# Layer norm roots moved from VectorE to GpSimd, and a scatter stage that runs a pair ahead, in a two-layer graph kernel

### What does this kernel compute?

```python
# layer 0
xn = layernorm(x)
x = x + gcn_residual(xn, edges, w) + linear_attention(xn)       # gathers and sums over edges
x = x + moe(layernorm(x))                                       # 8 experts, all computed, 2 weighted
# layer 1
xn = layernorm(x)
g = relu(segment_sum(w[:, None] * (xn @ W.T)[src], dst) + bias)
q = phi(xn @ Wq + bq); k = phi(xn @ Wk + bk); v = xn @ Wv + bv
a = xn + (q @ (k.T @ v) / (q @ sum(k))) @ Wo + bo               # by heads
a = layernorm(a) * g1 + b1                                      # variance + 1e-5, inverse root
a = layernorm(a + relu(a @ W1 + c1) @ W2 + c2) * g2 + b2        # the same again
x = x + g + a
x = x + slice_attention(layernorm(x))
```

### Which lines change?

In fin0 the records and places have four buffers. The first three pairs' records are loaded ahead of the weights, and later ones two pairs ahead. The scatters of pair i now wait for TensorE's progress in pair i - 1, and those of pair 0 for nothing but the records. In sum1 the twelve VectorE instructions are removed; GpSimd computes each inverse root with two instructions, an addition of 1e-5 and a power of -0.5, ahead of its gather group 3 (second norm of the supertile before) and of group 7 (first norm).

```diff
-        rec = sb("rec", [LANES, 2, RPP, 3], I32)
-        pos = sb("pos", [LANES, 2, RPP], I32)
+        rec = sb("rec", [LANES, 4, RPP, 3], I32)
+        pos = sb("pos", [LANES, 4, RPP], I32)
...
+        def by_fours(eng, run):
+
+            run(0, 0, 0)
+            with eng.Fori(0, (NP - 2) // 4) as m:
+                for q in range(1, 5):
+                    run(m * 4 + q, q % 4, m + q // 4)
+            run(NP - 1, (NP - 1) % 4, (NP - 1) // 4)
...
+            def load_records(i, ring):
+                eng.dma_start(rec[0:P, ring, :, :], k.rec_d[:, bass.ds(i * RPP, RPP), :]).then_inc(rec_in[ring], 16)
+                eng.dma_start(pos[0:P, ring, :], k.pos_d[:, bass.ds(i * RPP, RPP)]).then_inc(rec_in[ring], 16)
+
+            eng.wait_ge(spare_lanes, 5)
+            for i in range(3):
+                load_records(i, i)
...
-            def run(i, n, turn, front=True, moe=True, back=True):
-                f, b = (i + 1 if moe else i), i - 1
+            def run(i, ring, front=True, moe=True, back=True, records=True):
+                f, b, n = (i + 1 if moe else i), i - 1, ring % 2
                 if front:
                     for j in range(TE):
                         if moe:
 
                             eng.wait_ge(S.h_chain, f * 8 - 1 + j)
                         eng.dma_start(x[:, j, :], k.x[bass.ds(f * (P * TE) + j * P, P), :]).then_inc(x_in[j], 16)
-                if moe:
-
-                    if not isinstance(i, int) or i > 0:
-                        eng.wait_ge(S.share_done, i)
-                    else:
-                        eng.wait_ge(spare_lanes, 3)
-                    eng.dma_start(rec[0:P, n, :, :], k.rec_d[:, bass.ds(i * RPP, RPP), :]).then_inc(rec_in[n], 16)
-                    eng.dma_start(pos[0:P, n, :], k.pos_d[:, bass.ds(i * RPP, RPP)]).then_inc(rec_in[n], 16)
+                if moe and records:
+
+                    eng.wait_ge(S.share_done, i)
+                    load_records(i + 2, (ring + 2) % 4)
...
-            pipeline(eng, run)
+            run(0, 0, moe=False, back=False)
+            run(0, 0, back=False, records=False)
+            with eng.Fori(0, (NP - 6) // 4) as m:
+                for q in range(1, 5):
+                    run(m * 4 + q, q % 4)
+            for i in range(NP - 5, NP - 1):
+                run(i, i % 4, records=(i + 2 < NP))
+            run(NP - 1, (NP - 1) % 4, front=False, records=False)
+            run(NP, NP % 4, front=False, moe=False)
...
             eng.memset(rec[:, :, :, :], 0).then_inc(spare_lanes, 1)
-            for n in range(2):
-                eng.iota(pos[:, n, :], [[LANES - P, RPP]], base=P * k.ROWS + n * RPP * (LANES - P) - P,
+            for ring in range(4):
+                eng.iota(pos[:, ring, :], [[LANES - P, RPP]], base=P * k.ROWS + ring % 2 * RPP * (LANES - P) - P,
                          channel_multiplier=1).then_inc(spare_lanes, 1)
             eng.sem_inc(S.share_done, 1)
 
-            def run(i, n, turn, front=True, moe=True, back=True):
-                if not moe:
-                    return
-                eng.wait_ge(rec_in[n], turn * 32 + 32)
+            def run(i, ring, turn):
+                n = ring % 2
+                eng.wait_ge(rec_in[ring], turn * 32 + 32)
                 eng.nop(nofuse=True)
                 for group in range(NE):
-                    if group:
-                        eng.wait_ge(S.up_done, i * 16 + group * 2)
+                    if not isinstance(i, int) or i > 0:
+                        eng.wait_ge(S.up_done, (i - 1) * 16 + group * 2 + 1)
                         eng.nop(nofuse=True)
                     for r in range(group * RPP // NE, (group + 1) * RPP // NE):
                         eng.indirect_dma_start(
-                            out=k.sorted_recs, out_offset=bass.IndirectOffsetOnAxis(ap=pos[:, n, r:r + 1], axis=0),
-                            in_=rec[:, n, r, :], in_offset=None).then_inc(scattered[n], 16)
+                            out=k.sorted_recs, out_offset=bass.IndirectOffsetOnAxis(ap=pos[:, ring, r:r + 1], axis=0),
+                            in_=rec[:, ring, r, :], in_offset=None).then_inc(scattered[n], 16)
                     if group == 1 and (not isinstance(i, int) or i > 0):
 
-                        eng.wait_ge(scattered[1 - n], (turn + n) * (16 * RPP))
+                        eng.wait_ge(scattered[1 - n], (turn * 2 + (ring + 1) // 2) * (16 * RPP))
                         eng.sem_inc(S.share_done, 1)
 
-            pipeline(eng, run)
+            by_fours(eng, run)
...
+            eng.memset(neg_half[:], -0.5).then_inc(S.power_ready, 1)
...
+            eng.wait_ge(S.power_ready, 1)
+
+            def rstd(which, i):
+
+                eng.wait_ge(mv_ready[which], i + 1)
+                eng.nop(nofuse=True)
+                eng.tensor_scalar(ve[:, which, :], mv[:, which, :, 1], LN_EPS, None, ALU.add).then_inc(rs_steps[which], 1)
+                eng.wait_ge(rs_steps[which], i + 1)
+                eng.nop(nofuse=True)
+                eng.tensor_tensor(rs[:, which, :], ve[:, which, :], neg_half[:], ALU.pow).then_inc(rs_ready[which], 1)
+
             def run(i):
+                first = isinstance(i, int)
                 for half in range(2):
                     for g in range(half * GRPS // 2, (half + 1) * GRPS // 2):
+                        if g == 3 and not first:
+                            rstd(1, i - 1)
+                        if g == 7:
+                            rstd(0, i)
                         agg.gather_group(i, half, g)
 
             supertiles(eng, run)
+            rstd(1, k.NSUP - 1)
...
-            def inverse_root(which, i, first, last):
-
-                v, a, r = ve[:, which, :], root[:, which, :], rs[:, which, :]
-                for step in range(first, last):
-                    if step == 0:
-                        eng.wait_ge(mv_ready[which], i + 1)
-                        eng.nop(nofuse=True)
-                        ins = eng.tensor_scalar(v, mv[:, which, :, 1], LN_EPS, None, ALU.add)
-                    else:
-                        eng.wait_ge(rs_steps[which], i * 11 + step)
-                        if step == 1:
-                            ins = eng.tensor_scalar(a.bitcast(I32), v.bitcast(I32), 1, None, ALU.logical_shift_right)
-                        elif step == 2:
-                            ins = eng.tensor_scalar(r.bitcast(I32), a.bitcast(I32), -1.0, ROOT_SEED, ALU.mult, ALU.add)
-                        elif step % 3 == 0:
-                            ins = eng.scalar_tensor_tensor(out=a, in0=r, scalar=-0.5, in1=r, op0=ALU.mult, op1=ALU.mult)
-                        elif step % 3 == 1:
-                            ins = eng.tensor_tensor(a, a, v, ALU.mult)
-                        else:
-                            ins = eng.scalar_tensor_tensor(out=r, in0=a, scalar=1.5, in1=r, op0=ALU.add, op1=ALU.mult)
-                    ins.then_inc(rs_ready[which] if step == 11 else rs_steps[which], 1)
...
-                    if h < 2 and not isinstance(i, int):
-                        inverse_root(1, i - 1, 4 + h * 4, 8 + h * 4)
...
                     elif h == 7 or h == 8:
                         add_attention(i, h - 7)
-                        if h == 8:
-                            inverse_root(0, i, 0, 4)
-                    elif h == 9:
-                        inverse_root(0, i, 4, 8)
-                    if h == 10:
-                        inverse_root(0, i, 8, 12)
-                    if h in (10, 11, 14):
+                    elif h in (10, 11, 14):
...
-                    elif h == 23:
-                        inverse_root(1, i, 0, 4)
 
             supertiles(eng, run)
-            inverse_root(1, k.NSUP - 1, 4, 12)
```

More of the change, by code:

```diff
@@ L36 @@
 LN_EPS = 1e-5
-ROOT_SEED = 1597463007.0
 class Shared:
@@ L1334, in finish_layer0 @@
         LN_X2, LN_H, LN_MIX, LN_X1 = range(4)
+        ROOT_SEED = 1597463007.0
         B2_AFTER = 4
@@ L1341, in finish_layer0 @@
         x_in = [sem(f"x_in{j}") for j in range(TE)]
-        rec_in = [sem(f"rec_in{n}") for n in range(2)]
+        rec_in = [sem(f"rec_in{n}") for n in range(4)]
         scattered = [sem(f"scattered{n}") for n in range(2)]
@@ L2151, in sum_layer1 @@
         beta = [sb(f"beta{n}", [P, D]) for n in range(2)]
-        root = sb("roots", [P, 2, TS])
+        neg_half = sb("neg_half", [P, TS])
         xn = sb("xn", [P, TS, D])
@@ L2169, in sum_layer1 @@
         w_in, x_in, stored = (sem(n) for n in ("w_in", "x_in", "stored"))
-        names = ("consts", "T1_done", "T1_kept", "q_done", "q_below", "q_kept", "q_exp", "phi_ready",
+        names = ("consts", "power_ready", "T1_done", "T1_kept", "q_done", "q_below", "q_kept", "q_exp", "phi_ready",
                  "den_done", "z_chain", "z_spread", "rows_ready", "phin_ready", "attn_done", "y_added", "y1_steps", "T2_done",
@@ L2173, in sum_layer1 @@
         S = Shared()
-        (S.consts, S.T1_done, S.T1_kept, S.q_done, S.q_below, S.q_kept, S.q_exp, S.phi_ready,
```

(1 more changed line is left out.)

### Where does the old version spend its time?

One profiled execution on the slowest core, in us unless ns is written; L12 is line 12 of the kernel. 1 busy time (PEld: TensorE's weight loads), 2 busy tenths in 40 slices (PEclk: granted clock), 3 DMA queues, 4 the chain that ended last, 5 costly groups with the idle time before them and its releaser, 6 DMA issues. The chain is left out here.

```text
span 8800.1 us, 141639 instructions
## 1 busy us (share of the span) xinstructions
PE 7083.7 (80%) x33929; PEld 5349.3 (61%) x33929; DVE 6391.5 (73%) x22399; ACT 1746.0 (20%) x3475; POOL 5528.3 (63%) x5831
## 2 busy tenths in 40 slices
PE   4856676666667699999999985888888888888989
PEld 3644555545545477777777763555665555565658
DVE  5767877777777688888888864666666666667974
ACT  1120000000000044444444430111111111112211
POOL 3226777777777577777777775666666666660002
PEclk7667888888888799999999996888888888888989
DMA  1014333333333300000000003333333333333437
GB/s 53 30 58 121 108 108 111 108 110 108 108 111 107 91 22 21 21 20 21 21 21 21 21 17 86 103 105 105 101 103 102 100 104 103 103 100 96 126 103 217
DMA packets 451207, 724.78 MB, mean 82 GB/s; under 512 B 144672, under 2 KB 304613, under 8 KB 450193
## 3 DMA queue, kind: packets, MB, share of 16 engines
q0 software_dynamic: 235408, 493.09, 19.8%
q1 hardware_dynamic: 215180, 224.92, 8.7%
q10 hardware_dynamic: 130, 2.55, 0.1%
HBM read 611.64 MB, written 108.50 MB: 82 GB/s over the span
## 5 line engine op out<-in xcount | busy, mean ns | idle before, releaser
L879 POOL DMA_INDIRECT sum_gathered<-table,sum_idx x3600 | 3495.7, 971 | 1361.0 <-issue 1040.8
L943 PE MATMUL sum_agg_res<-sum_gathered,sum_lay 125*125 125x256 f32 x7200 | 2263.6, 454 | 972.5 <-DVE sum_lay L909 425.6
L943 PEld LDWEIGHTS sum_agg_res<-sum_gathered,sum_lay 125*125 125x125 f32 x7200 | 1473.0, 219 | 1520.8 <-DVE all_sums L928 1142.4
L928 DVE TENSOR_TENSOR all_sums<-all_sums,sum_agg_res 125x256 f32 x3600 | 1509.9, 419 | 904.4 <-PE sum_agg_res L943 735.9
L1453 POOL DMA_INDIRECT sorted_recs<-fin_rec,fin_pos x1700 | 1727.8, 1016 | 572.2 <-issue 499.3
L909 DVE TENSOR_SCALAR sum_lay<-all_lane,sum_dloc_now,sum_w_now 125x125 f32<-125x125 f32 x3612 | 1292.7, 358 | 92.3 <-issue 76.4
L1950 PE MATMUL fin_ps_dn<-fin_w,fin_hidden 128*125 128x256 f32 x3200 | 809.8, 385 | 1.0 <-DVE fin_acc L1537 1.0
L1942 PE MATMUL fin_ps_up<-fin_tokens_T,fin_w 128*128 128x250 f32 x3200 | 804.1, 378 | 1.1 <-ACT fin_hidden L1817 1.1
L1950 PEld LDWEIGHTS fin_ps_dn<-fin_w,fin_hidden 128*125 128x125 f32 x3200 | 568.0, 187 | 119.2 <-issue 43.2
L1942 PEld LDWEIGHTS fin_ps_up<-fin_tokens_T,fin_w 128*128 128x128 f32 x3200 | 572.0, 191 | 96.2 <-ACT fin_hidden L1817 26.2
L1817 ACT ACTIVATE fin_hidden<-fin_ps_up,fin_b 128x250 f32<-128x250 f32 x800 | 376.2, 471 | 772.9 <-PE fin_ps_up L1942 771.7
(11 more groups left out here) (532 smaller groups left out, 10834.9 us busy)
## 6 DMA issues: line engine op xcount, KB each, us to landing
sum_gathered<-table,sum_idx POOLq DMA_INDIRECT x3600
sorted_recs<-fin_rec,fin_pos POOLq DMA_INDIRECT x1700
slice_weights<-slices_sw SPq DMA_DIRECT2D x50, 480.0 KB
out_sw<-slice_weights SPq DMA_DIRECT2D x50, 480.0 KB
deg_x_tiles<-in_x SPq DMA_DIRECT2D x100, 125.0 KB
sum_x_tiles<-in_x SPq DMA_DIRECT2D x100, 125.0 KB
fin_x<-in_x SPq DMA_DIRECT2D x100, 125.0 KB
x<-fin_acc SPq DMA_DIRECT2D x100, 125.0 KB
```

Of the source, the lines that this page charges most:

```text
L879: eng.indirect_dma_start(out=self.rows[:, s % self.RING, :], out_offset=None, in_=self.table, in_offset=bass.IndirectOffsetOnAxis(ap=self. ...
L928: eng.tensor_tensor(sums, sums, res, ALU.add).then_inc(self.added, 1)
L943: eng.matmul(self.res[s % self.RES][:, 0, :], self.lay[:, g % 2, l, :], self.rows[0:P, s % self.RING, :], start=True, stop=True).then_inc( ...
```

### How fast was the old version?

| | |
|---|---|
| median of 3 runs | 8808.55 us |
| the profiled execution's own time, its span | 8801.7 us, 8800.1 us |
| TensorE matmul, share of the span | 7083.7 us, 80% |
| VectorE | 6391.5 us, 73% |
| GpSimd | 5528.3 us, 63% |
| granted TensorE clock, mean | 0.886 |
| 3220 to 4900 us (fin0): TensorE, VectorE, GpSimd busy | 1652.77, 1391.65, 1295.30 of 1680 us; clock 1.00 |
| 5240 to 5320 us (after fin0's last pair): TensorE, GpSimd busy | 18.08, 48.02 of 80 us |
| the inverse roots on VectorE, 5300 to 7600 us: the six lines L2281 to L2293 | 43 passes, 93.3 us busy, 21.7 us idle ahead of them |
| a GpSimd add of 1e-5 to variances elsewhere (L2760, 125 x 2) | 220 ns each |

### What happened to the run time?

Faster: a run takes 1.4% less time than it did.

The changed kernel takes 8685.42 us (median of 6 runs, 8680.62 to 8695.18), against 8806.99 us before (6 runs). The ratio is 0.9864, 95% interval [0.9851, 0.9876]: 1.4% faster, 122 us. The total that was predicted, 8684 us, is hit, but its two parts are not: in the profiled executions fin0 gave 17 us and not 45, sum1 with what follows 101 us and not 80.

A forecast was written before the change was run, and what follows sets the result against it. TensorE was taken to pace fin0, with GpSimd hardly slack, and VectorE then TensorE to hold each sum1 supertile. 8808.55 - 45 (fin0) - 80 (sum1) gave about 8684 us, range 8640 to 8755 us, 8 times in 10.

The forecast's parts named there:

- two parts: The predicted savings: 45 us in fin0 and 80 us in sum1, taken from 8808.55 us.
- VectorE holds the first half of a supertile, TensorE the second: sum1: VectorE holds the ring in a supertile's first half, TensorE in the second; 102 us for each supertile.
- 3.2 of 5.3 us are realised, 80 us in all: sum1: roots take 5.3 us of VectorE per supertile; 3.2 us counted as gain, 80 us over 25 supertiles.
- GpSimd takes the roots inside its 11 us of waiting: sum1: GpSimd's four small instructions per supertile, near 1.5 us per root, fit inside its 11 us wait for TensorE.
- The length that it gave a root: sum1: near 1.5 us of GpSimd for each root, with the waits of its instructions.
- Earlier records and an earlier gate cover the 53.1 us; 45 us less: fin0: most of 47.9 us from records and up to 23.4 us from gates cover the block-end wait; 45 us less.
- The estimate that TensorE starts 5 us later: fin0: loads ahead of the weights wait for GpSimd's set-up, delaying TensorE's start by 5 us or so.
- The way to a slower kernel, VectorE standing at h = 10 until GpSimd reaches its root: sum1: root behind six gathers (7.6 us) stalls VectorE, losing 58 us; about 8827 us; slower by over 0.2%: chance 0.03.

### Why the predicted time was right, and its two parts were not

**Main cause.** The kernel became 1.4% faster chiefly because VectorE no longer runs twelve small instructions for each of 50 inverse roots in sum1, where it held the ring of gather, layout, product and sum. With the change in sum1 alone the kernel took 8701.55 us instead of 8811.02, with the change in fin0 alone 8784.74. When VectorE ran the same twelve instructions again on tiles that nobody reads, with GpSimd still making the roots that count, the kernel took 8787.37 us, a ratio of 0.9971 to the kernel before, the same as with the change in fin0 alone: all of sum1's gain was gone.

**"VectorE holds the first half of a supertile, TensorE the second": right.** Each of the half groups h = 16 to 21 takes 4.7 us before and after, with VectorE waiting for TensorE. Those that had held root instructions became shorter: h = 0 from 2.55 to 2.03 us, h = 8 from 5.33 to 4.22, h = 9 from 3.97 to 3.09, h = 10 from 4.04 to 3.33, h = 23 from 7.28 to 6.39 (at h = 1 nothing was gained). That is 4.1 us, h = 11 grew from 3.01 to 3.36, and the supertile went from 101.95 to 97.99 us.

**"3.2 of 5.3 us are realised, 80 us in all": mechanism right, size too small.** It was 4.0 us for a supertile, and 101.5 us from the first gather to the end. The prediction priced VectorE's time alone. TensorE's clock is a part that it didn't price: TensorE runs at 1.2 GHz at h = 23 and in places of the first half, 27.3 us of each supertile before the change and 21.5 us after it. The same eight products of the attention, on the changed kernel's timeline in two supertiles, first at 2.4 GHz and then at 1.2 GHz:

```profile
5708.71 1.99 PE L2492 MATMUL sum_ps_C<-all_composed,sum_phi 128*125 128x256 f32 x8
...
6591.29 3.78 PE L2492 MATMUL sum_ps_C<-all_composed,sum_phi 128*125 128x256 f32 x8
```

The changed kernel's busy times around each of them, with a granted clock (PEclk) of 1.00 and of 0.50:

```profile
core 0: us, PE busy (x) PEld busy (x) DVE busy (x) ACT busy (x) POOL busy (x), PEclk, DMA share, GB/s
5708.70:5710.70 2.00, 2.00 (x10) 1.77 (x10) 1.42 (x5) 0.00 (x0) 1.63 (x2) 1.00 0.40 104
...
6590.60:6595.00 4.40, 4.29 (x10) 3.11 (x11) 1.85 (x6) 0.00 (x0) 3.37 (x4) 0.50 0.40 117
```

If TensorE had been busy through all of the 5.8 us, twice the clock would give back 2.9 us of the 4.0. The traces hold it closer: TensorE is busy in sum1 for 2145.3 us before and 2103.8 us after with the same 7,850 instructions, 1.7 us less for each supertile. So the clock's direct share lies between nothing and about 1.7 us. No run separates it from VectorE's time, since both go together. (The Trainium skill, "TensorE: Matmul & The Clock Gate", Part 1, has the same two levels, half rate and full rate, set by how busy the engine has been recently. That the level rises as the pauses shrink agrees: 0.886 to 0.899 in the mean.)

**"GpSimd takes the roots inside its 11 us of waiting": half wrong.** Its waits for TensorE did take them up, 280.6 us before and 85.5 us after. But without any root on either engine the kernel took 8634.47 us, 51 us less than the changed one, and with roots that GpSimd made and nobody read it took 8670.13 us. So GpSimd's four instructions for each supertile, with the wait for their result, cost about 51 us, a term that the prediction put at nothing. The length that it gave a root was right: an addition of 0.25 us and a power of 1.11 us, 1.5 us with the small pauses about them, wait for the variances left out. The gain in sum1 is what VectorE gave up, about 150 us (8784.74 less 8634.47), less these 51. The price seems to hang on how tight the ring is: with VectorE's twelve instructions in place GpSimd's roots cost 3 us (8787.37 less 8784.74), which is within the noise.

How they cost it isn't settled: the rows put only 1.8 us of VectorE's waiting on a root, and TensorE waits for a gather for 17.4 us in all, at sum1's start. Two places show in the traces. In the kernel without roots h = 7, the attention's products, took 4.71 us in the mean instead of 5.66, which is the 1.99 and 3.78 us above in another mixture: 6 of 25 supertiles had the slow form there, and 17 in the changed kernel. And h = 11 took 3.06 us instead of 3.36 both without roots and with roots that nobody read, 8 us in the whole of sum1, so that part goes with the reading of the result; idle time ahead of VectorE's additions without a named cause was 99.4 us in the changed kernel, 83.8 us with unread roots and 73.9 us without any.

**"Earlier records and an earlier gate cover the 53.1 us; 45 us less": wrong, 17 us.** The prediction let GpSimd's end move by all that it would no longer wait for, most of 47.9 us for the first records and up to 23.4 us for TensorE at the gates, enough to cover the wait at the block's end, and took off 5 us for TensorE's later start. The records came as predicted: the wait for them fell by 44.6 us. Two steps failed. The gates' 23.4 us didn't go: with the first pair scattered at once, the second waited for TensorE's first expert for 13.5 us, and all gate waits came to 30.9 us. And the scatters' own time, taken as unchanged without a reason, grew by 20.1 us: ten more of them, each lying beside VectorE's two-operand instructions, took over 2 us instead of 0.96 (that VectorE lengthens them is argued from this coincidence, and no run tested it). 44.6 - 7.5 - 20.1 is 17.0 us.

The 17 us are one execution's. In five executions with this fin0 the scatters were busy for 1736.1 to 1758.0 us (1727.8 and 1728.9 us in two with the old one), the gates' waits were 25.8 to 30.9 us (23.4 and 20.8 us), and the stretch from fin0's first GpSimd instruction to the first gather took 2347.2 to 2368.8 us (2375.3 and 2375.8 us): 7 to 29 us less. By the medians the change in fin0 alone gave 26 us, by its interval 16 to 36, so the predicted 45 is out of reach of both.

Without any gate on the scatters (8674.21 us) the wait at the block's end is still 32.4 us: 1,700 scatters at 1.03 us and 0.3 us between them need 2270 us from first to last, and TensorE's last work of the block ends 24.5 us ahead of the last scatter. Once the records are early, GpSimd's own work sets the end of fin0. The estimate that TensorE starts 5 us later was a little high: its wait for the last vector ahead of the weights grew from 14.1 to 16.6 us, and its first expert product started 3.5 us later.

**The way to a slower kernel, VectorE standing at h = 10 until GpSimd reaches its root: did not happen.** VectorE waited 1.8 us in the whole of sum1. At group 7 GpSimd was the one that waited: 44.9 us for the variances in all, over 17 waits.

The errors of the two terms, 28 us too much in fin0 and 21 us too little in sum1, nearly cancelled. That the total came within 2 us of the measured time was luck and says nothing for the split.

### What carries over to other kernels?

A start that is brought forward moves the end by less if the engine then meets other waits or its instructions get longer. Before counting on it, add up the engine's whole work over the block, its instructions times their mean duration with the pauses between them, set that on the new start, and compare with the end of the engine that is to finish beside it. Small dependent instructions on the engine that holds a ring cost their full time there, and work that goes to an engine with 11% of waiting isn't free either: here it gave back a third of what VectorE's removal was worth. To find out what such a move is worth, run the removed instructions again on dead tiles, and run a kernel without them on any engine. Here the first took 102 us more than the changed kernel, the net gain, and the second 51 us less, the price.

### What did the runs show of the hardware?

An indirect DMA's instruction on GpSimd lasts 0.96 us in the median, and up to 3.17 us while VectorE runs two-operand instructions on SBUF back to back. In fin0 such scatters of over 2 us, 34 to 50 of 1,700 in eight traces, add 64 to 99 us together, and executions of the same fin0 differ by 22 us in it. How the two engines fall in phase is the likely reason, which no run tested. (The Trainium skill, "SBUF — State Buffer", Who interferes with whom, says that a VectorE instruction with two SBUF inputs contends with a GpSimd instruction that reads SBUF. The timeline agrees with it, 3.15 us beside four such groups, and all 44 long scatters of the changed kernel ran beside the same two of them; no run took the VectorE instructions away, so it is a coincidence in time that is shown.)

The removal of both engines' root instructions shortened the supertile by 6.1 us in its trace, beside the 5.3 us that they took of VectorE, and the time at 1.2 GHz by 9.5 us. That more is won than was removed would fit a clock that rises when the pauses get shorter, but the trace is that of the fastest of four executions, and 0.8 us for a supertile, 20 us in all, is less than the 24 us by which executions with the same sum1 differ.
